# Attention scores as float32r matmuls over 32 rows, four heads side by side, instead of bfloat16 matmuls over 64 rows, two heads side by side

### What is the reference?

```python
# x: (4, 1024, 128) float32; 16 heads of 8
for i in range(4):
    xn = layer_norm(x, ln1_w[i], ln1_b[i])
    q, k, v = split(xn @ Wi.T + bi)                      # heads of 8
    scores = einsum('bhqd,bhkd->bhqk', q, k) / sqrt(8)
    scores = scores + mask                               # causal, and slope[h] * (k - q)
    out = einsum('bhqk,bhkd->bhqd', softmax(scores), v)
    x = x + out @ Wo.T + bo
    xn = layer_norm(x, ln2_w[i], ln2_b[i])
    x = x + gelu(xn @ ffn1_w[i].T + b1) @ ffn2_w[i].T + b2
...
x = _layernorm(x + _L0_ffn_ref(x))     # gated FFN of scaled ternary weights, 512 wide
x = _layernorm(x + _L1_attn_ref(x))    # no mask; softmax of 16 heads, differential
x = _layernorm(x + _L1_ffn_ref(x))     # top-1 of 8 experts, 128 -> 512 -> 128
```

### Which lines change?

Queries and keys are split into two float32r parts instead of three bfloat16 ones; three products (high by high, high by low, low by high) stand in 24 of a head's 32 rows, and the last 8 rows hold the maxima and the position terms. Four heads of a team lie in the four row groups of TensorE, and a bank holds scores of one head only, so that up to four banks are filled side by side (before two). The second ScalarE copy and the last subtraction of each split fall away, as do half of the DMAs that move the parts into place; the buffers' bytes stay the same. The causal mask is added by four matmuls of 32 columns to a diagonal tile in place of two of 64. A unit of 512 queries has 12 score banks and 12 turned ones in place of 10 and 10, the turned scores of its third key tile filling 256 columns of four banks in place of 512 of two. The maxima are transposed in float32 instead of bfloat16. The constant rows come to the chip's memory once, into 32 partitions, and are copied from there; the scheduler is given a cost of at least 0.107 us for a piece of scores, and its orders change with all this.

```diff
-HROWS = 64
-Q_PARTS = (0, 0, 0, 1, 2, 1)
-K_PARTS = (1, 2, 0, 0, 0, 1)
+HROWS = 32
+Q_PARTS = (0, 0, 1)
+K_PARTS = (0, 1, 0)
 PART_BLOCKS = len(Q_PARTS)
-PARTS = 3
+PARTS = 2
 
 
 ROW_BLOCKS = HROWS // HD
-EXTRA_BLOCKS = ROW_BLOCKS - PART_BLOCKS
 MAX_ROW, MAX_STEP = PART_BLOCKS, HROWS // 2
+MASK_PARTS = P // HROWS
...
-            self.st += [[piece(0, h, 2), piece(2 * P, h + 2, 2)] for h in range(2)]
-
-            self.groups = [((0,), 4), ((1, 3), 8), ((2,), 10)]
+            self.st += [[piece(0, h, 2)] for h in range(TEAM)]
+
+            self.groups = [((0,), 4), ((1, 3), 8), ((2,), 12)]
...
+        if nt == 4:
+            shapes = [[score(3, 0)], [score(2, 0)], [score(0, 0), score(1, 0)]]
+        elif self.causal and tile0 == 4:
+            shapes = [[score(0, 0)], [score(1, 0)], [score(0, 1), score(1, 1)]]
+        else:
+            shapes = [[score(r, kb)] for r in range(nt) for kb in range(self.key0 // HT, (self.keys + HT - 1) // HT)]
+
         self.banks = []
-        by_half = []
-        for half in range(2):
-            banks = []
-            scores = [(r, h, kb, min(HALF, n - kb * HALF), self.causal and n - kb * HALF <= HALF)
-                      for r in range(nt) for h in range(half, TEAM, 2)
-                      for n in [(tile0 + r + 1) * P if self.causal else self.keys * P]
-                      for kb in range(self.key0 // HT, (n + HALF - 1) // HALF)]
-            for score in sorted(scores, key=lambda a: (-a[3], a[2])):
-                for b in banks:
-                    col = b[-1][0] + b[-1][1][3]
-                    if col + score[3] <= HALF:
-                        b.append((col, score))
-                        break
-                else:
-                    banks.append([(0, score)])
-            by_half.append(banks)
-        self.banks = [b for both in zip(*by_half) for b in both]
-
-    def place(self, h):
-
-        return h % 2, 2 * self.team + h // 2
+        for shape in shapes:
+            for h in range(TEAM):
+                bank, col = [], 0
+                for r, kb, m, ends in shape:
+                    bank.append((col, (r, h, kb, m, ends)))
+                    col += m
+                self.banks.append(bank)
...
+    def stream(self, what, i):
+
+        pieces = [m for _, (_, _, _, m, _) in self.banks[i]] if what == "score" else [w for _, _, _, _, w in self.st[i]]
+        return 0.012 + sum(max(m / 2400, 0.107) for m in pieces) + (0.027 * MASK_PARTS if self.diagonals(what, i) else 0)
...
+        def apart(first, second, most):
+            pick = []
+            for these in (may.get(first, [])[:most], may.get(second, [])):
+                for t in these:
+                    if len(pick) == min(free, WIDEST) or self.tasks[t]["head"] in [self.tasks[p]["head"] for p in pick]:
+                        break
+                    pick.append(t)
+            return pick
         fewest = sorted(may, key=lambda w: self.open[w])
-        for what in fewest:
-            if free >= 2 and len(may[what]) > 1 and half(may[what][0]) != half(may[what][1]):
-                return may[what][:2]
-        return may[fewest[0]][:1]
-
-
-
-
-
-LATE_COUNTS = {"weights0": 3, "k_extra1": 2, "weights1": 6, "lambdas": 1, "later": 12, "weights2": 6, "weights3": 6}
+        if len(may) == 1:
+            return apart(fewest[0], fewest[0], 0)
+        return max((apart(*order, most) for order in (fewest, fewest[::-1]) for most in (2, 1, 3)), key=len)
...
-                add("ACT", ("part2", k, x), act_cost(W) + 0.04, [("rest", k, x)], 0, signals=("part2",))
-                add(splits, ("part3", k, x), pool_cost(W) if k else dve_cost(W), [("part2", k, x)], 1, signals=(f"part3{int(k == 0)}",))
...
-        k_buf = sb("k_buf", [P, 2, PAIRS, T], BF16)
-        hidden = k_buf[:].rearrange("p l a t -> p (l a t)").bitcast(F32)
-        hidA = hidden[:, 0:FT * T].rearrange("p (f t) -> p f t", f=FT)
-        q_bufs = [sb(f"q_buf{i}", [P, PAIRS, nt * P], BF16) for i, (_, nt) in enumerate(BLOCK_TILES)]
-
-        diff_bufs = [q_bufs[0][:].rearrange("p a t -> p (a t)")[:, b * PAIRS * HALF // 2:(b + 1) * PAIRS * HALF // 2]
-                     .rearrange("p (a t) -> p a t", a=PAIRS) for b in range(2)]
+        k_bufs = []
+        with nc.sbuf_tensor("k_buf0", [P, TEAMS, T], F32R) as first_keys:
+            k_bufs.append(first_keys)
+        hidA = sb("hidA", [P, FT, T])
+        k_bufs.append(sb("k_buf1", [P, TEAMS, T], F32R))
+        q_bufs = [sb(f"q_buf{i}", [P, TEAMS, nt * P], F32R) for i, (_, nt) in enumerate(BLOCK_TILES)]
...
+                e.dma_start(raw(q_bufs[a.blk][MAX_ROW::MAX_STEP]),
+                            zeros[0:8, 0:a.W].unsqueeze(1).broadcast_to([8, TEAMS, a.W])).then_inc(A[f"q_loaded{a.blk}"], 16)
...
+        q_stage, k_stage = th1[0:HROWS], th2[0:HROWS].rearrange("p f d -> p (f d)")[:, 0:T]
+
+        def move_q_extra(e, blk):
+            e.wait_ge(S0["staged"], 2 * 16)
+            e.dma_start(raw(q_bufs[blk][PART_BLOCKS::ROW_BLOCKS]), q_stage[:, :, 0:sides[blk].W]).then_inc(A[f"q_loaded{blk}"], 16)
+
+        def move_k_extra(e, par):
+            e.wait_ge(S0["staged"], 2 * 16)
+            e.dma_start(raw(k_bufs[par][PART_BLOCKS::ROW_BLOCKS]), k_stage.unsqueeze(1).broadcast_to([HROWS, TEAMS, T]))\
+                .then_inc(S0[f"k_extra{par}"], 16)
...
-                        rows, (_, pair) = u.rows(head), u.place(head)
-                        mm = nc.tensor.matmul(b[:, col:col + m], queries_of(u)[rows, pair, r * P:(r + 1) * P],
-                                              k_buf[rows, u.layer % 2, pair, kb * HALF:kb * HALF + m],
+                        rows = u.rows(head)
+                        mm = nc.tensor.matmul(b[:, col:col + m], queries_of(u)[rows, u.team, r * P:(r + 1) * P],
+                                              k_bufs[u.layer % 2][rows, u.team, kb * HALF:kb * HALF + m],
                                               start=begins, stop=ends)
                     else:
-                        mm = mask(b, places, u.rows(u.half("score", i)), 0, step + 2, ends)
+                        mm = mask(b, places, u.rows(u.head("score", i)), 0, step + MASK_PARTS, ends)
...
-                    shift = [0, max(0, len(steps[0]) - len(steps[-1])) if items[0][0] == items[-1][0] else 0]
-                    for step in range(max(w + len(a) for w, a in zip(shift, steps))):
-                        for (what, n, i), w, a in zip(items, shift, steps):
-                            if 0 <= step - w < len(a):
-                                (score if what == "score" else turned_scores)(units[n], i, a[step - w], step == w,
-                                                                                           step - w == len(a) - 1)
+                    ends = []
+                    for (what, _, _), a in zip(items, steps):
+                        ends.append(max([len(a)] + [end for (other, _, _), end in zip(items, ends) if other == what]))
+                    for step in range(max(ends)):
+                        for (what, n, i), a, end in zip(items, steps, ends):
+                            at = step - (end - len(a))
+                            if 0 <= at < len(a):
+                                (score if what == "score" else turned_scores)(units[n], i, a[at], at == 0, at == len(a) - 1)
...
-                    nc.tensor.transpose(dst[0:8 * u.nt, 0:P // 2].bitcast(BF16), max_bf[:, n % 2, 0:8 * u.nt],
-                                        identb[:, :]).then_inc(A["ring_full"], 1)
+                    nc.tensor.transpose(dst[0:8 * u.nt, 0:P], max_hl[:, n % 2, 0:8 * u.nt], ident[:, :]).then_inc(A["ring_full"], 1)
...
-                    nc.scalar.activation(part[:, 0, 0:a.W], full[:, 0:a.W], ACT.Identity).then_inc(C["part1"], 1)
-
-                def part2(k, x_):
-                    a = sides[k]
-                    full, part = (q32s, k32s)["qk".index(x_)][a.chain], (q_parts, k_parts)["qk".index(x_)][a.chain]
-                    name = f"rest{int(k == 0)}"
-                    e.wait_ge(C[name], value(name, ("rest", k, x_)))
-                    nc.scalar.activation(part[:, 1, 0:a.W], full[:, 0:a.W], ACT.Identity).then_inc(C["part2"], 1)
+                    nc.scalar.activation(part[:, 0, 0:a.W].bitcast(F32R), full[:, 0:a.W], ACT.Identity).then_inc(C["part1"], 1)
...
-                    if u.uniform(i):
-                        _, (r, h, kb, m, _) = scores[0]
-                        c = kb * HT - u.key0
-                        taken = nc.vector.tensor_reduce(
-                            parts[:, r, h:h + 3:2, c:c + m // P],
-                            b[:, 0:2 * m].rearrange("p (h c k) -> p h c k", h=2, k=P), op=ALU.max, axis=AX.X)
-                    else:
-                        for col, (r, h, kb, m, _) in scores:
-                            c = kb * HT - u.key0
-                            taken = nc.vector.tensor_reduce(
-                                parts[:, r, h, c:c + m // P],
```

(89 more changed lines are left out.)

213 lines of the change are left out of this document (85 added, 128 removed).

### Where does the old version spend its time?

The page is one execution under the profiler, slowest core; times in us unless marked ns, Lnnn a source line. Parts: engine busy times, 40 slices in busy tenths (PEclk is TensorE's granted clock), DMA queues, the critical chain, the costliest instruction groups (busy, mean ns, idle before and its releaser), DMA issues.

```text
span 791.4 us, 20068 instructions; the slowest of 8 cores (786.2 to 791.4 us)
## 1 busy us (share of the span) xinstructions
PE 740.9 (94%) x7868; PEld 423.5 (54%) x7868; DVE 597.6 (76%) x1491; ACT 551.7 (70%) x1070; POOL 187.1 (24%) x309
## 2 busy tenths in 40 slices
PE   6799999999999999999999999998999988998996
PEld 5454454655554655545565556543553443344996
DVE  4789889998999899888899998822263699991433
ACT  3267977888888889886978888882341476578552
POOL 2213223414414222512242413130110112320000
PEclk8679999999999999999999999999999999999999
DMA  8345203010103010100210110020122120000000
GB/s 173 99 130 184 76 18 83 22 27 6 42 2 85 10 43 4 42 5 16 75 44 4 42 32 2 8 82 7 54 57 57 54 61 2 2 2 2 1 7 7
DMA packets 38556, 33.04 MB, mean 42 GB/s; under 512 B 6976, under 2 KB 33600, under 8 KB 38208
## 3 DMA queue, kind: packets, MB, share of 16 engines
q1 hardware_dynamic: 37600, 30.97, 14.4%
q10 hardware_dynamic: 864, 0.79, 0.4%
HBM read 16.23 MB, written 0.26 MB: 21 GB/s over the span
## 4 chain that ended last, share of the span: by engine, by line
PE 72%; ACT 11%; DVE 8%; issue 5%; POOL 1%; DMA 1%; SPq 1%; POOLq 0%; DVEq 0%; ACTq 0%
PE psum L1349 18%; PE psum L1291 11%; PE psum L1304 9%; PE psum L1472 8%; ACT probs L1635 7%; DVE parts L1751 5%; PE psum L1403 4%; PE psum L1411 4%; PE psum L1320 3%; PE psum L1435 3%; PE psum L1374 2%; PE psum L1541 2%; PE psum L1550 2%; PE psum L1462 2%; PE psum L1369 1%
## 5 line engine op out<-in xcount | busy, mean ns | idle before, releaser
L1635 ACT ACTIVATE probs<-psum 128x512 f32<-128x512 f32 (+1 forms) x736 | 377.9, 590 | 98.0 <-PE psum L1304 47.5
L1751 DVE TENSOR_REDUCE parts<-psum 128x4 f32<-128x512 f32 (+1 forms) x704 | 402.2, 618 | 57.9 <-PE psum L1291 39.3
L1349 PE MATMUL psum<-probs,v_aug 128*18 128x256 f32 (+3 forms) x2816 | 191.7, 386 | 9.5 <-ACT probs L1635 7.5
L1291 PE MATMUL psum<-k_buf,q_buf 64*128 64x512 bf16 (+3 forms) x896 | 190.1, 341 | 6.5 <-DVE parts L1751 2.5
L1304 PE MATMUL psum<-q_buf,k_buf 64*128 64x256 bf16 (+3 forms) x1408 | 187.8, 275 | 5.0 <-DVE parts L1751 1.7
L1320 PE MATMUL psum<-eye,later 64*128 64x64 bf16 (+1 forms) x1280 | 112.5, 208 | 0.0
L1291 PEld LDWEIGHTS psum<-k_buf,q_buf 64*128 64x128 bf16 x896 | 60.9, 95 | 92.4 <-DVE parts L1751 32.1
L1349 PEld LDWEIGHTS psum<-probs,v_aug 128*18 128x18 f32 x2816 | 64.4, 97 | 77.0 <-ACT probs L1635 25.0
L1304 PEld LDWEIGHTS psum<-q_buf,k_buf 64*128 64x128 bf16 x1408 | 71.8, 94 | 58.9 <-DVE parts L1751 18.4
L1320 PEld LDWEIGHTS psum<-eye,later 64*128 64x128 bf16 x1280 | 82.8, 96 | 21.5 <-issue 2.6
L1134 POOL CAST max_bf<-neg_max 128x8 bf16<-128x8 f32 (+1 forms) x60 | 11.7, 195 | 290.7 <-DVE neg_max L1761 269.9
(11 more groups left out here) (171 smaller groups left out, 810.1 us busy)
## 6 DMA issues: line engine op xcount, KB each, us to landing
q_buf<-q_part SPq DMA_DIRECT2D x60, 64.0 KB, 2.0
k_buf<-k_part SPq DMA_DIRECT2D x30, 128.0 KB, 2.4
q_buf<-q_part SPq DMA_DIRECT2D x24, 128.0 KB, 2.4
k_buf<-k_part SPq DMA_DIRECT2D x48, 64.0 KB, 2.0
f<-in_layer_f SPq DMA_DIRECT2D x8, 256.0 KB, 3.5
th<-in_tern_h SPq DMA_DIRECT2D x2, 1024.0 KB, 8.1
f<-in_moe_w SPq DMA_DIRECT2D x8, 256.0 KB, 4.3
th<-in_moe_w SPq DMA_DIRECT2D x8, 256.0 KB, 3.5
```

Source lines behind the costliest of these rows:

```text
L1291: mm = nc.tensor.matmul(b[:, col:col + m], queries_of(u)[rows, pair, r * P:(r + 1) * P], k_buf[rows, u.layer % 2, pair, kb * HALF:kb * HAL ...
L1349: mm = nc.tensor.matmul(bank(PV_BANK)[32 * h:32 * h + SUMS, c0:u.W], v_augs[u.layer % 2][:, j, u.team // 2 * TEAM + h, (HD + 1) * u.part:( ...
L1635: nc.scalar.activation(probs[:, at % PROBS, 0:u.seen(i)], b, ACT.Exp).then_inc(A["exp_done"], 1)
L1751: taken = nc.vector.tensor_reduce(parts[:, r, h, c:c + m // P], b[:, col:col + m].rearrange("p (c k) -> p c k", k=P), op=ALU.max, axis=AX.X)
```

### What were the times without the change?

| | |
|---|---|
| Time, median of 3 runs | 795.43 us (793.7 to 796.69) |
| The profiled execution's own time | 793.21 us |
| Its span, slowest core (all cores) | 791.4 us (786.2 to 791.4) |
| TensorE matmul busy | 740.9 us, 94% of the span |
| TensorE weight load busy | 423.5 us, 54% |
| VectorE busy | 597.6 us, 76% |
| ScalarE busy | 551.7 us, 70% |
| GpSimd busy | 187.1 us, 24% |
| Granted TensorE clock, mean | 0.972 |

### What was expected?

The prediction took TensorE to bound the causal layers, with VectorE the next limit less than a tenth away. Its sum was 795 - 20 - 4 - 3 + 5 = 773 us; it predicted 774 us, between 748 and 806.

### What happened to the run time?

New time over old: 1.167, so slower.

| | before | after |
|---|---|---|
| Time, median | 796.06 us | 927.41 us |
| Ratio of after to before | | 1.167 (95% interval 1.1595 to 1.1744) |
| Span, slowest core | 791.4 us | 924.1 us |
| TensorE matmul busy | 740.9 us, 94% | 875.9 us, 95% |
| TensorE weight load busy | 423.5 us, 54% | 538.1 us, 58% |

The account below looks back on a forecast made before the run.

Parts of the forecast that it names:

- TensorE limits the causal layers: In the causal layers, TensorE's matmul pipe, busy 98.07 and 97.21 us of 100, was taken as the limit.
- VectorE would limit next, 95% busy: In the causal stage, VectorE would reach about 95% busy, so the stage shrinks to about 430 us, by 20.
- filling up to four banks at once would about halve the stream time of the scores: Score matmuls: up to four banks filled at once instead of two; if that halved stream time, some 90 us off the chain.
- The gain of some 90 us on the chain: Chain of waits: scores and mask hold about 182 of 791 us; halved score stream time would take some 90 us off.
- The rival: Score weight loads: float32r costs like float32, one after another, 160 us more against 90 saved; about 835 us; slower had chance 0.24.
- 4 us in the differential attention: Differential stage: more room, VectorE at 80.12 and TensorE at 111.21 of 120 us, but projections too; saves 4 us.
- 3 for shorter splits and fewer DMAs: At the start and ahead of the differential scores: shorter splits and halved part DMAs save perhaps 3 us.
- 5 given back for more exponentials and mask matmuls: Two more exponentials per wide unit, more and smaller mask matmuls and the float32 transposition cost about 5 us.

### Why was the prediction wrong?

The kernel was forecast at 774 us and took 927.41, a ratio of 1.167 to the kernel before.

**That TensorE limits the causal layers was right,** and it stayed so: it holds 84% of the chain of waits after, 72% before. That VectorE would limit next, 95% busy, never came about: between 450 and 550 us, at full clock, it was busy 85% of the time.

**The step that failed first: filling up to four banks at once would about halve the stream time of the scores.** The form does allow it: in a steady stream of 512 columns, 32 rows of float32r four side by side cost 58 ns for a bank, 64 rows of bfloat16 two side by side 109. But the kernel seldom fills four. In TensorE's instruction order 353 of the 790 fills (groups of banks started side by side) have one bank and only 81 four: 1.94 banks on average against 1.64 before. With half the rows a bank, that makes 62 of TensorE's rows at work in an average fill where 105 were; it is a count of the order, and neighbouring fills can overlap. At full clock the four row groups brought nothing visible: with the score matmuls of the changed kernel reading bfloat16, VectorE, whose busy time measures progress there, was busy 9.04 of 10 us in the causal layers, before 9.07.

**The step that was not in the sum at all: the clock.** The gain of some 90 us on the chain, half of what scores and mask held, was priced at the clock of before. After, the mean granted clock is 0.855 instead of 0.972. The rows show two levels, 2.4 and 1.2 GHz (and under 5 us at 0.81 of 2.4 near the end), so about (1 - 0.855) x 2 x 924.1 us = 268 us were spent at the lower one, before (1 - 0.972) x 2 x 791.4 = 44 us. It is not idleness: between 50 and 150 us TensorE shows busy 99.95 of 100 us at a clock of 0.52. A stream of float32r matmuls on 32 rows alone brings the clock from 1.00 to 0.50, while one on 64 rows (bfloat16) alone, just as gapless, keeps 1.00; the two differ in rows and in type. The Trainium skill, "TensorE: Matmul & The Clock Gate", section "What's actually happening", names the same two levels and lets the gate follow how busy TensorE has been; the traces agree on these levels, show a third of 0.81 besides, and show the lower clock on a TensorE that is busy throughout. In the kernel before, reading 32 of each head's 64 rows, with the same instructions in the same order, took 838.07 us (1.056 times) at a clock of 0.906, and lost next to nothing where the clock was 1.00 (VectorE busy 8.98 of 10 us, against 9.07); the values of its scores changed as well. Letting every score matmul of the changed kernel read 64 rows, in the same order, brought the clock up again, from 0.855 to 0.942 in float32r and from 0.921 to 0.969 in bfloat16. So fewer rows at work lower the clock. The type has a part too: with 32 rows in the same order it is 0.921 in bfloat16 and 0.855 in float32r.

**The rival was half right.** The prediction's other outcome had float32r weights load as slowly as float32 ones, one after the other whatever the row group, and so 835 us. The size of a load was right: 187 ns at full clock against 94 for bfloat16, and 191 for plain float32 in the kernel before. The Trainium skill, same page, section "Weight-path perf modes", says that the fast weight load needs 128 weights and a type other than FP32; the loads fit that. That they never overlap was wrong: side by side, a piece of 256 columns cost 31 ns. They cost in short bursts of fills between other matmuls: one of six pieces of 256 columns took 0.44 us against 0.33 in bfloat16, one of a single piece of 512 took 0.42 against 0.33. With 323 bursts in TensorE's order that is about 32 us, an estimate from these two. It fits the slower progress at full clock: VectorE busy 8.42 of 10 us, and 9.04 with bfloat16 in the same order.

**The main cause of the measured outcome** is that the change, with 32 rows a head and float32r, fills less of TensorE at a time, and the clock granted is then 1.2 GHz for about 268 us instead of 44. In the causal layers VectorE's progress at the lower clock is 5.32 of 10 us, at the full one 8.42, so 37% of that time is lost: 99 us against 16, an estimate that uses the same share for the other stages and for the kernel before. That is 83 of the 133 us between the two spans. By this estimate the remaining 50 are lost at full clock, about 32 of them to the dearer float32r bursts. The runs cut it another way: the changed order and 32 rows, in bfloat16, took 825.09 us, 29 to 32 more than before (796.06, or 792.79 as measured beside this run); float32r on top of that some 100 more, part of them again through the clock, which went from 0.921 to 0.855. So 32 rows alone cost the smaller part, and 32 rows with float32r the whole. Float32r costs at 64 rows too: 937.82 us against 856.09, at clocks of 0.942 and 0.969.

**The terms of the lesser kind** (4 us in the differential attention, 3 for shorter splits and fewer DMAs, 5 given back for more exponentials and mask matmuls) can't be made out beside these losses, and no run took them one by one. VectorE's and ScalarE's busy times hardly moved, 597.6 to 603.9 and 551.7 to 550.3 us.

**What stays open:** how rows at work and short waits inside a burst add up to the clock that is granted, and so how much of float32r's 100 us is price and how much clock. Rows at work can't be the whole of it: of the 268 us at the lower clock about 120 lie before 140 us and 66 between 750 and 850 us, while from 150 to 550 us, with scores filled in the same form, the clock was 0.93 to 1.00 in every window of 100 us. What starts each fall is open. An extra matmul over all rows ahead of each fill, meant to hold the clock up, took 1,297 us at a clock of 0.714. The matmul behind the extra one started 0.16 us later, for 53 ns of columns, so each change from full rows to row groups cost time of its own; how that lowers the clock is not shown.

### What carries over to other kernels?

Before a matmul is made narrower to run more of them side by side, count from the instruction order how many really will: here fewer rows at work lowered the granted clock while TensorE's busy time stayed at 94 to 95%, and a kernel bound by TensorE pays for the lower clock in all its matmuls, changed or not. Check the clock row first when matmuls that nobody touched become slower. And price a type by short bursts between other matmuls, as the kernel has them, not by a steady stream alone.

### What did the runs show of the hardware?

- 32 rows of float32r alone at 100% busy lower the granted clock from 1.00 to 0.50; 64 rows of bfloat16 alone do not (51.97 us for 240 banks, clock 1.00).
- Halving the rows of the score matmuls, with the instructions and their order kept, lowered the mean clock from 0.972 to 0.906.
- The granted clock can also stand at 0.81: from 90 to 150 us in the run with 64 rows of float32r, and for under 5 us near the end of the changed kernel.
- Row groups run truly side by side: 217 ns for a bank with 64 rows alone, 109 with two groups of 64, 55 with four of 32, all 512 columns of bfloat16.
- A float32r weight load takes 187 ns in a stream, a bfloat16 one 94, with 64 rows and with 32; with groups side by side it hides (58 against 55 ns for a bank of 512 columns, 31 against 28 for 256), in a short burst it does not (about 0.1 us more for one load and for six).
- VectorE's reduces took 0.58 us each at a TensorE clock of 0.52 and 0.57 at 1.00.
